# Wider weighted value products in two attention layers, and the experts' second bias added on VectorE

## The edit

The value operand of each weighted product is read six times over (a step of zero in its access pattern), so that 102 columns are moved. The output runs over the next five heads' columns, which the later products overwrite in order; the last heads run into unused columns of the bank. The experts' second bias is broadcast to all 128 partitions when it is loaded (6 KB for each partition), the one-row product goes, and VectorE adds p times the bias to the residual rows ahead of the wait for the product.

```diff
-        eb2 = sb("eb2", [1, E, D])
+        eb2 = sb("eb2", [128, E, D])
...
+        o_bank, SPILL = [bank[3], bank[0]], 6
...
-            sp.dma_start(eb2[:], io["e_b2"]).then_inc(S["moe_in"], 16)
+            sp.dma_start(eb2[:], bcast("e_b2", eb2)).then_inc(S["moe_in"], 16)
...
+            def spilled(l, hd):
+
+                return o_bank[l][:TT, hd * (DH + 1):(hd + SPILL) * (DH + 1)]
+
...
-                    m = mm(o_ps[0][:, hd * (DH + 1):(hd + 1) * (DH + 1)], pT0[t % 2][:, 3 * (hd % 4) + hd // 4, :], va[0][t % 2][:, hd, :],
+                    m = mm(spilled(0, hd), pT0[t % 2][:, 3 * (hd % 4) + hd // 4, :], view(va[0][t % 2][:, hd, :], [[0, SPILL], [1, DH + 1]]),
...
-                    m = mm(o_ps[1][:, hd * (DH + 1):(hd + 1) * (DH + 1)], pT[:, 6 * (hd % 2) + hd // 2, :], va[1][t % 2][:, hd, :],
+                    m = mm(spilled(1, hd), pT[:, 6 * (hd % 2) + hd // 2, :], view(va[1][t % 2][:, hd, :], [[0, SPILL], [1, DH + 1]]),
...
                     for k in range(FM):
-                        mm(bank[4 * u + 3][:, 0:D], hT[u][:, k, :], w2[:, bass.ds(ex[u], 1), k, :], start=(k == 0), stop=False)
-                    mm(bank[4 * u + 3][:, 0:D], ones[:], eb2[:, bass.ds(ex[u], 1), :], start=False, stop=True).then_inc(S["y_ready"], 1)
+                        m = mm(bank[4 * u + 3][:, 0:D], hT[u][:, k, :], w2[:, bass.ds(ex[u], 1), k, :], start=(k == 0), stop=(k == FM - 1))
+                    m.then_inc(S["y_ready"], 1)
...
+            def second_bias(j, q):
+
+                ex = nc.vector.value_load(owner[0:1, bass.ds(j, 1)], min_val=0, max_val=E - 1)
+                v.scalar_tensor_tensor(xg[q][:, R_H:R_H + D], eb2[:, bass.ds(ex, 1), :], xg[q][:, R_P:R_P + 1], xg[q][:, R_H:R_H + D],
+                                       ALU.mult, ALU.add).then_inc(S["bias_in"], 1)
+
...
                     for u in range(2):
+                        second_bias(j0 + q0 + u, q0 + u)
+                    for u in range(2):
                         q = q0 + u
+                        dve.wait_ge(S["bias_in"], j0 + q + 1)
                         dve.wait_ge(S["y_ready"], j0 + q + 1)
```

More of the change, by code:

```diff
@@ L89, in build @@
         tidx = sb("tidx", [1, NS + 2])
-        ones = sb("ones", [1, 128])
         tokid = sb("tokid", [TT, NT], U32)
@@ L269, in build @@
                  "hot_ready rk_ready pre_ready plan slot_ready owner_ready rows_in rows_ready scat_done warmed "
-                 "xgT_tr xgT_evac w1_ready hid_ready hgel_ready y_ready y_evac").split()
+                 "xgT_tr xgT_evac w1_ready hid_ready hgel_ready y_ready y_evac bias_in").split()
         S = {k: sem(k) for k in names}
@@ L442, in _ @@
                 broadcast_positions(t)
-            g.memset(ones[:], 1.0).then_inc(S["ms_small"], 1)
-            pool.wait_ge(S["ms_small"], 1)
             g.tensor_tensor(warm[:], eps[:], eps[:], ALU.add).then_inc(S["warmed"], 1)
@@ L472, in _ @@
                 g.memset(oT1[u][KC:KC + 1, :, :], 1.0).then_inc(S["ms_small"], 1)
-            pool.wait_ge(S["ms_small"], 7)
+            pool.wait_ge(S["ms_small"], 6)
             ln_root(0, 0)
@@ L661, in _ @@
             pe.wait_ge(S["wt_in"], 16 * NW)
-            pe.wait_ge(S["ms_small"], 7)
+            pe.wait_ge(S["ms_small"], 6)
             def turn_tokens0(t):
```

## What the kernel has to compute

```python
# both attention layers, per image: N tokens, 12 heads of 16 channels
attn = softmax(scores, axis=-1)                       # (heads, N, N)
out = einsum('bhnm,bhmd->bhnd', attn, v)              # the weighted value products
# second layer's feed-forward: 8 experts, each token goes to its top one with probability p
hid = gelu(x @ W1[e] + b1[e])
y = hid @ W2[e] + b2[e]                               # b2: (8, 192)
result = x_residual + p * y
```

## The kernel as it stood

| | |
|---|---|
| median of 3 executions | 1004.4 us (997.81 to 1020.68) |
| profiled execution: time, span | 1001.63 us, 999.8 us |
| TensorE busy | 864.3 us (86%) |
| VectorE, ScalarE, GpSimd busy | 597.9, 514.4, 252.9 us |
| granted clock, whole span | 0.848 |
| granted clock 0 to 350 us | 0.99 |
| granted clock, seven windows of 50 us from 450 to 800 us | 0.73, 0.86, 0.83, 0.79, 0.70, and 0.70; 0.77 from 750 to 800 |
| TensorE busy in those seven windows | 43.48, 45.19, 45.80, 47.24, 47.70, 44.59 and 43.45 us |
| granted clock 900 to 950 us | 1.00 |

### Its profile

The page is one execution under the profiler, slowest core; times in us unless marked ns, Lnnn a source line. Parts: engine busy times, 40 slices in busy tenths (PEclk is TensorE's granted clock), DMA queues, the critical chain, the costliest instruction groups (busy, mean ns, idle before and its releaser), DMA issues.

```text
span 999.8 us, 16389 instructions
## 1 busy us (share of the span) xinstructions
PE 864.3 (86%) x5956; PEld 651.1 (65%) x5957; DVE 597.9 (60%) x1358; ACT 514.4 (51%) x948; POOL 252.9 (25%) x269
## 2 busy tenths in 40 slices
PE   4699999999999978798889999999988876089997
PEld 3356555556665645477677777878877766079996
DVE  6799989999999993534555454444454324123322
ACT  2567747687767650235666665655574522012221
POOL 1321111113111120125645433431221101601111
PEclk9999989999999999566788787867677755589999
DMA  7001300040000000000112111111111114321210
GB/s 218 18 18 31 75 17 17 18 175 17 18 19 15 2 2 2 15 24 26 29 38 46 26 41 45 37 30 37 46 26 37 32 19 187 96 56 45 59 57 1
DMA packets 38204, 42.90 MB, mean 43 GB/s; under 512 B 27546, under 2 KB 31223, under 8 KB 37923
## 3 DMA queue, kind: packets, MB, share of 16 engines
q1 hardware_dynamic: 35860, 37.83, 14.1%
q0 software_dynamic: 1984, 3.85, 1.3%
q10 hardware_dynamic: 288, 0.25, 0.1%
HBM read 31.71 MB, written 14.64 MB: 46 GB/s over the span
## 4 chain that ended last, share of the span: by engine, by line
PE 74%; DVE 9%; issue 4%; ACT 4%; POOL 3%; DMA 1%; POOLq 0%; DVEq 0%; ACTq 0%
PE psum L601 15%; PE psum L962 6%; PE psum L612 6%; PE psum L838 4%; PE psum L973 4%; PE psum L725 4%; PE psum L682 4%; PE psum L577 3%; PE psum L850 3%; PE psum L566 2%; PE psum L827 2%; PE psum L816 2%; PE psum L696 2%; DVE wmapT L1299 2%; POOL slots_in L543 2%
## 5 line engine op out<-in xcount | busy, mean ns | idle before, releaser
L601 PE MATMUL psum<-wmapT,hpix 126*96 126x400 f32 x512 | 191.9, 515 | 1.3 <-DVE samp L1306 1.3
L1299 DVE TENSOR_TENSOR wmapT<-wmapT,tentx 126x800 f32<-126x800 f32 (+1 forms) x128 | 135.3, 1057 | 6.6
L1024 ACT ACTIVATE wmapT<-pall,pixneg 126x800 f32<-126x800 f32 (+1 forms) x128 | 119.2, 956 | 20.1 <-POOL pall L437 19.7
L601 PEld LDWEIGHTS psum<-wmapT,hpix 126*96 126x96 f32 x512 | 79.9, 165 | 73.0 <-issue 71.1
L437 POOL PARTITION_BROADCAST pall<-prowx x16 | 32.1, 2009 | 284.6 <-issue 247.4
L1290 DVE TENSOR_SCALAR wmapT<-wmapT 126x800 f32<-126x800 f32 (+1 forms) x128 | 82.9, 648 | 1.5 <-ACT wmapT L1024 0.6
L612 PE MATMUL psum<-wdcn,samp 128*104 128x192 f32 x384 | 67.6, 334 | 11.0 <-issue 10.6
L1222 ACT ACTIVATE hT<-psum 128x768 f32<-128x768 f32 x20 | 16.2, 812 | 114.8 <-PE psum L962 114.8
L612 PEld LDWEIGHTS psum<-wdcn,samp 128*104 128x104 f32 x384 | 62.8, 173 | 14.9 <-issue 14.6
L962 PE MATMUL psum<-xgT,w1s 96*128 96x128 f32 x480 | 58.2, 282 | 0.1
L962 PEld LDWEIGHTS psum<-xgT,w1s 96*128 96x128 f32 x480 | 56.3, 196 | 2.5 <-issue 2.0
(11 more groups left out here) (231 smaller groups left out, 1698.9 us busy)
## 6 DMA issues: line engine op xcount, KB each, us to landing
w<-in_e_w SPq DMA_DIRECT2D x16, 576.0 KB
xcol<-in_xcol SPq DMA_DIRECT2D x32, 189.0 KB, 3.4
rel_scratch<-se SPq DMA_DIRECT2D x16, 375.4 KB
slots_in<-in_empty SPq DMA_DIRECT2D x1, 3860.0 KB
xg<-slots_in SPq DMA_DIRECT2D x20, 193.0 KB, 2.4
rel<-rel_scratch SPq DMA_DIRECT2D x64, 31.7 KB
wdcn<-in_dcn_w SPq DMA_DIRECT2D x1, 1152.0 KB
raw<-in_f_w SPq DMA_DIRECT2D x2, 576.0 KB, 8.4
```

What stands on the lines that cost most here:

```text
L601: m = mm(samp_ps[b % 2][:C1, 0:TAPS * POS], hpix[t % 3][:, b, k, :], wmapT[t % 2][:, k, b, :, :], start=(k == 0), stop=(k == NK - 1))
L1024: nc.scalar.activation(wmapT[t % 2][:n, k, b, :, :], pall[t % 2][:n, 0, b, :, :], ACT.Abs, bias=pixneg[:n, 1 + k:2 + k]).then_inc(absy_rea ...
L1299: v.tensor_tensor(w, w, tentx[:n, b, :, :], ALU.mult).then_inc(map_ready, 1)
```

## Forecast, written ahead of the run

The prediction took attention to be bound by TensorE at a falling clock. From 1004 us it took 36 for the clock, added 8 for columns and took 10 for the experts' bias: 966, stated as 962, range 932 to 992.

## Measured

The kernel now needs 5.7% less time.

The kernel takes 946.05 us (943.24 to 952.45) against 1007.0 us before: a ratio of 0.9432, 95% interval 0.9339 to 0.9526. The profiled execution spans 941.0 us, 58.8 less than the 999.8 of before. The chain of waits divides that into four stretches.

The account below looks back on a forecast made before the run.

Parts of the forecast that it names:

- The direction: Whole kernel: faster by over 2% at 0.77, within 2% at 0.17, slower at 0.06.
- both mechanisms: Attention: wider products hold TensorE's clock, 28 us gained net; experts: one-row bias products leave the chain, 10 us.
- streamed columns would hold the clock: Attention, weighted value products: streaming six times the columns keeps TensorE's granted clock up, which averaged 0.77 over 450 to 800 us.
- the rival that busy time sets the clock: Attention, follow-ups' rival: TensorE's busy time sets the clock, columns hardly matter, gain comes from elsewhere; no chance given.
- The step that put the falls during or just behind the narrow products: Attention: the clock falls during or just behind the 17-column products, where TensorE loads much and streams little; no size.
- Most of the falls were forecast to vanish: Attention: with six times the columns streamed, most falls of TensorE's clock were expected to vanish; no count given.
- Falls for other causes: Attention: these, idle gaps and ScalarE's and VectorE's latencies remain, so only half of some 73 us was taken.
- The size of the clock's gain: Attention, 450 to 800 us: half of some 73 us, 36, less 8 for columns: 28 us gained, perhaps a little more.
- the 11 ns an instruction: Weighted value products: 102 columns cost about a 104-column transpose's 110 ns, 11 ns more, 8 us over 768 instructions.
- The bias product was on the chain: Expert stage: one-row products stand in the chain, 0.53 and 0.51 us; ten pairs lose about 1.04 us each, 10 us.
- the larger bias load: Ahead of the experts: it goes before the slots' scatter and should hide; no time charged.
- The way to a slower kernel: Clock stays, wide products cost 20 to 40 ns more, 15 to 30 us, bias load delays experts: about 1025 us; slower 0.06.

## Looking back

### Why the prediction was right, and where its sizes were off

The kernel was forecast at 962 us (932 to 992), by TensorE's clock in the attention layers and the bias product off the experts' chain; it took 946.05 against 1007.0. The direction held, and both mechanisms; the sizes of their terms were off.

**The main cause is the clock in attention.** With the products' columns moved six times, the attention stretch fell from 422.1 to 380.2 us, 41.9 of the 58.8 us between the two profiles; the granted clock there rose from 0.73 to 0.87. With the wide products alone it was 381.1 us at 0.87 and the kernel 960.7, and with the bias change alone 426.0 at a clock of 0.73, so the columns did it. Less of the stretch was spent at the lower level, 1.2 GHz: as a clock of 0.73 over 422.1 us is 228 us at the half level (2 x 0.27 x 422.1), and 0.87 over 380.2 is 99: 57% of that time went.

**The forecast said that TensorE was busy and yet slow, and that streamed columns would hold the clock.** That held, and the rival that busy time sets the clock did not. From 450 to 700 us TensorE's busy share was 0.92 before (229.41 of 250) at a clock of 0.78, and 0.88 after (219.93 of 250) at 0.93: less busy in the records, with the higher clock. As a higher clock itself shortens busy time, the firmer sign is a fall: with only the first layer's products wide, one lasted 13.5 us with TensorE recorded busy in all of it. Three times the columns gave a clock of 0.88. All that comes with a column (moved values, multiplications, written results) grew with it, and which of those the chip counts was not tried.

The Trainium skill, in "TensorE: Matmul & The Clock Gate", Part 1, says that a monitor sets the clock by how busy TensorE has been of late, and that it has two levels, half and full. The two levels agree: stretches here stand at 0.50 or 0.51 inside a fall and at 1.00 beside it. The busy share of TensorE's records did not tell which level held, as the shares of 0.92 and 0.88 show.

**The step that put the falls during or just behind the narrow products held for the kernel before.** Read in half-microsecond stretches from 450 to 700 us, the clock stood below 0.75 for 108 us there, in 15 falls, and 14 of these begin during the narrow products of either layer or within about 1 us behind them (two of the 14 have a gap of 1.5 to 1.6 us in TensorE's work up to 3.3 us ahead as well). One of these, behind the first layer's, has no idle time of TensorE ahead of it or in it (the timeline's line, then two stretches, the clock third from the end):

```profile
610.07 1.27 PE L682 MATMUL psum<-va,pT 104*104 104x17 f32 x12
```

```profile
609.00:612.00 3.00, 3.00 (x45) 2.74 (x44) 2.64 (x14) 2.40 (x6) 1.50 (x3) 0.91 0.03 5
612.00:618.00 6.00, 6.00 (x33) 4.43 (x30) 2.19 (x5) 3.46 (x7) 1.24 (x2) 0.50 0.00 0
```

**Most of the falls were forecast to vanish, and they did.** With the whole change 36.5 us in the same 250 us are below 0.75 (37.5 with the wide products alone), and five falls begin there, none of them just behind the wide products. The query/key products behind the first layer's products took 42.8 us before and 30.6 after; behind the second layer's it was 32.4 and 25.6.

**Falls for other causes remained, as the forecast allowed.** All five begin 0.8 to 2.2 us behind a gap of 1.5 us in TensorE's work, four of them behind the gap ahead of one group of the second layer's transposes. That gap of 1.5 us stands there three times from 450 to 700 us before (and four times at 1.0 to 1.4) and nine times after, so the faster TensorE waits there more, and not every such gap brings a fall. The wide products do not stop those falls. They seem to shorten them: with the second layer's products narrow and the first's wide, five such falls last 10 to 20.5 us, and with both wide four last about 7 each; one of 17 us with the wide products alone is an exception. The kernel after, by stretches (us, then busy us of each engine, the clock third from the end), has such a fall:

```profile
616.50:618.00 1.50, 1.20 (x14) 1.23 (x14) 0.43 (x2) 0.86 (x3) 1.50 (x3) 1.00 0.00 0
618.00:619.00 1.00, 0.75 (x9) 0.41 (x7) 1.00 (x4) 0.84 (x2) 0.59 (x2) 1.00 0.00 0
619.00:625.50 6.50, 6.50 (x50) 6.36 (x50) 1.40 (x5) 2.18 (x3) 0.74 (x2) 0.51 0.21 59
626.00:636.00 10.00, 10.00 (x97) 7.97 (x96) 6.82 (x18) 7.74 (x16) 2.63 (x4) 1.00 0.12 15
```

Each layer's products guard a stretch of their own. With only the first layer wide the kernel took 980.0 us, and with only the second 970.6 and 964.3, against 989.3 with neither and 946.05 with both (all with the bias on VectorE). Both together gave 43 us, more than the two gains added (9, and 19 to 25); why is not shown.

**The size of the clock's gain was short.** The forecast took half of the 73 us that a clock of 1.00 throughout would give, 36, less 8 for the columns: 28. Measured was 41.9. The 73 us counted only 450 to 800 us, but the clock was low ahead of it and behind it too (0.56 from 400 to 450, 0.53 from 800 to 850): worked out in the same way, the whole attention stretch holds 101.5 us (0.27 of 376.05 busy). Half of it was near: busy time fell by 53.0 us (376.05 to 323.02). Of this, 11.1 us came back as longer idle gaps, for which the forecast had no term of its own. And the columns cost less than the 11 ns an instruction that a 104-column transpose suggested: 24 second-layer products went from 2.37 to 2.44 us at the full clock, 3 ns each, and 12 first-layer ones from 1.24 to 1.31, 6 ns each, some 3.4 us in all (an estimate from these rows for 16 tiles) instead of 8. The 24 weight loads beside the second-layer products take 2.27 us in both kernels, so most of the added columns hide under them.

**The bias product was on the chain, and cost more than the gaps it filled.** The forecast took the two gaps between second-layer products, 1.04 us a pair, 10 us in all; in the chain these are the one-row products themselves, 0.52 us each. A pair went from 11.13 to 9.70 us, and the stage from 119.4 to 104.6. Missed was that the products behind a one-row product ran late as well, 0.39 us a pair, as the weight loads around it stood idle: the loads' idle time fell from 10.2 to 0.5 us, and 4.8 us of loads went as well. VectorE took the 20 rows in 7.8 us and TensorE never waited for them; the larger bias load did not delay the start of the experts, as router and scatter took 55.5 us before and 55.4 after.

**The way to a slower kernel did not come about:** the clock did respond, and at the lower level the 24 wide products took 4.48 us where narrow ones took 4.34, 6 ns more for each and not 20 to 40.

### What to carry to other kernels

When TensorE is busy all the time and its granted clock is low, look for stretches of matrix products with few columns under full weight loads, and for the falls that begin in or behind them. Columns that hide under the next weight load are nearly free, so moving idle columns there can buy a higher clock for what follows, up to the next such stretch or gap in TensorE's work; in this kernel each layer needed its own. A product with a contraction of one row costs its load and the hold-up of its neighbours' loads as well, so where VectorE has spare time, a bias is cheaper there.

### What the runs showed of the hardware

Six times the columns, 102 for 17, added 3 ns to an instruction of 99 ns at the full clock and 6 ns to one of 181 at the lower, in the second layer's groups of 24. A fall of the clock lasted 13.5 us with TensorE recorded busy in all of it, so a busy engine alone did not bring the clock back at once. Two one-row products of 192 columns in a pair of expert tiles left gaps in the weight loads around them: without them the loads were busy 50.00 of 50 us, with them 45.50.
